# Reordering the head of the stream and the count bursts in a one-hot recommender layer

## The chip, the cores and the metric

One core of one Trainium2 chip runs the kernel. Its engines are TensorE (PE, with PEld for its weight loads), VectorE (DVE), ScalarE (ACT), GpSimd (POOL) and SyncE (SP), which issues the DMAs here. Each has its own queue of instructions, worked off in order, and they meet at semaphores. The metric is the device time of one execution in microseconds (us).

## The reference

1024 rows of 100 ids in 0 to 5000. Each row becomes a multi-hot vector over 5000 items (an id that occurs twice counts once; id 5000 is dropped), followed by two linear layers in float32:

```python
B, M, N, D, C = (1024, 100, 5000, 256, 625)
bipr = jnp.zeros((b, n + 1), jnp.float32)
bipr = bipr.at[jnp.arange(b)[:, None], x].set(1.0)
bipr = bipr[:, :-1]
h = bipr @ W1.T + b1
return h @ W2.T + b2
```

## The kernel before

The batch is cut into 8 tiles of 128 rows. For each tile t:

1. *Digits.* VectorE cuts each id into a low digit (7 bits) and a high digit (0 to 39) with four small operations (`cut`, L186). The digits are widened to pairs in bf16 (`widen`): by ScalarE in `widen_tile` (L282), or, for tiles 1 and 2 in the kernel before, by VectorE (L252, L254).
2. *One-hots.* VectorE compares the digits with a ramp (`one_hot`, L201). From tile 1 on a tile has three blocks: rows 0 to 64, 64 to 96 and 96 to 128. There is one buffer, `hot`, for all tiles, so a block waits until the tile before has been counted that far.
3. *Counts.* For each of the 128 rows one small matmul (128 low digits x 40 high digits, L357) counts the ids. A count burst is 32 rows, `count(t, n)` with n = 0 to 3; its results go to three PSUM banks, 11, 11 and 10 rows.
4. *Bits.* ScalarE takes the sign of each bank (L299), three instructions per burst, and writes the tile's multi-hot as `bits`.
5. *First layer.* 40 matmuls (k = 0 to 39), each with the bits of all 128 rows as weights and a high and a low part of W1 side by side as 512 columns (L374; L390 for tile 0). The first of them waits for the bits of the whole tile (L368). Both halves of the sum are in `acc`: ScalarE copies the first half (`take_high`, L304), VectorE adds the second (`add_halves`, L219) and so gets h.
6. *Second layer.* TensorE transposes h (`transpose_h`), ScalarE adds b1 (`take_hT`), TensorE multiplies by W2 in 8 matmuls (`second_layer`), VectorE adds b2 (`finish`), SP stores.

W1 arrives in 10 chunks of 4 k each. ScalarE writes each chunk's high part (`split_high`), GpSimd subtracts to get the low part (`split_low`). Chunk 9 is used whole, in full float32, by tile 0, straight from where it landed (L385).

The order on each engine is written out by hand. On TensorE, after the counts and the first layer of tile 0 with the counts of tile 1 between its chunks (L420 to L434), a loop over t (L436) runs the 40 matmuls of tile t+1 and puts between them the four bursts of tile t+2, the transposes of tile t and its second layer. `HI_BEFORE` says how many of the 40 are done ahead of each burst: 20, 27, 31 and 35, so 5 stand behind the last burst. The next turn begins with the first layer of the tile that was just counted. VectorE's loop (L261) runs per turn the one-hots of tile t+2, the sum h of tile t, the digits of tile t+3 and `finish(t)`; ScalarE's loop (L337) `take_high(t)`, then the four bursts of signs with `take_hT` behind the first and `widen_tile(t+3)` behind the second.

Of the kernel before, what the change touches and what calls it, by code (L numbers as in the profile page):

```python
# [29 lines left out]
WHOLE_CHUNKS = [9]  # L30


HI_BEFORE = [20, 27, 31, 35]
WARM_UP = 14
KEEP_WARM = 8

assert len(HI_BEFORE) == BURSTS and TILES % 2 == 0
assert CHUNK_HI * CHUNKS == HI and 11 * HI <= BANK


# [10 lines left out]
def recommender(nc, ids, w1, b1, w2, b2, out):  # L51
# [4 lines left out]
    with ExitStack() as ctx:  # L56
# [127 lines left out]
        @block.vector  # L184
        def _(dve):
            def cut(t, wrap, x_new, low, high):  # L186

                x = ids_i[:, rows_of(t)]
                if t > 0:
                    dve.wait_ge(digits_int, t)  # L190
                nc.vector.tensor_scalar(wrap, x, 0.0, float(N_IDS + 1), ALU.is_lt, ALU.mult).then_inc(vec_chain, 1)
                dve.wait_ge(vec_chain, 3 * t + 1)
                nc.vector.tensor_tensor(x_new, x, wrap, ALU.add).then_inc(vec_chain, 1)
                dve.wait_ge(vec_chain, 3 * t + 2)
                nc.vector.tensor_scalar(low, x_new, LO - 1, None, ALU.bitwise_and).then_inc(vec_chain, 1)
                nc.vector.tensor_scalar(high, x_new, LO_BITS, None, ALU.arith_shift_right).then_inc(digits_int, 1)  # L196

            def cut_past_gpsimd(t):
                cut(t, wrap_psum, id_psum, lows_i[:, rows_of(t)], ids_i[:, rows_of(t)])

            def one_hot(t, n):  # L201
                lo, hi = blocks_of(t)[n]
                if t > 0:
                    if n == 0 and t > 2:
                        dve.wait_ge(digits_ready, t - 2)

                    dve.wait_ge(counted, (t - 1) * COUNT_STEPS + hi // 32 * COUNT_SLOTS)
                rows = slice(t * TILE + lo, t * TILE + hi)
                for digits, at, width in ((lows, 0, LO), (highs, LO, HI)):
                    if t == 0 and n == 0 and digits is highs:  # L210
                        dve.wait_ge(highs_first, 1)
                    last = nc.vector.tensor_tensor(  # L212
                        hot[:, lo:hi, at:at + width].rearrange("m b (v w) -> m b v w", w=2),
                        digits[:, rows, :].unsqueeze(2).broadcast_to([IDS, hi - lo, width // 2, 2]),
                        digit_psum[0:IDS, 0:width].rearrange("m (v w) -> m v w", w=2).unsqueeze(1)
                        .broadcast_to([IDS, hi - lo, width // 2, 2]), ALU.is_equal)
                last.then_inc(hot_ready, 1)

            def add_halves(t):  # L219
                half = t % 2  # L220
                dve.wait_ge(h_high_ready, t + 1)
                if t > 0:
                    dve.wait_ge(hT_in_psum, t)
                nc.vector.tensor_tensor(h[:, :], acc[:, half * BANK + D:half * BANK + 2 * D], h_high[:, :], ALU.add)\  # L224
                    .then_inc(h_ready, 1)

            def finish(t):
                dve.wait_ge(fin_ready, t + 1)
                if t >= 2:
                    dve.wait_ge(y_stored[t % 2], (t // 2) * 16)  # L230
                nc.vector.tensor_tensor(y[:, t % 2, :], fin[:, 0:CLASSES], b2_s[:, :], ALU.add)\  # L231
                    .then_inc(y_ready, 1)

            dve.wait_ge(const_made, 1)
            nc.vector.tensor_copy(digit_bank[:, 0:LO // 2].bitcast(i32), digit[:, :].bitcast(i32))\
                .then_inc(digit_in_psum, 1)
            dve.wait_ge(ids_landed[0], 16)

            first_low, first_high = lows_i[:, rows_of(0)], ids_i[:, rows_of(0)]
            cut(0, first_low.bitcast(f32), first_high, first_low, first_high)  # L240
            dve.wait_ge(digit_in_psum, 1)
            dve.wait_ge(vec_chain, 3)
            widen(nc.vector.tensor_copy, lows, first_low, 0).then_inc(lows_first, 1)
            dve.wait_ge(lows_first, 1)
            for n in range(len(FIRST_BLOCKS)):
                one_hot(0, n)
            dve.wait_ge(ids_landed[1], 16)
            for t in range(1, 3):

                cut(t, wrap_psum, id_psum, low_psum, id_psum)  # L250
                dve.wait_ge(vec_chain, 3 * t + 3)
                widen(nc.vector.tensor_copy, lows, low_psum, t).then_inc(lows_first, 1)  # L252
                dve.wait_ge(digits_int, t + 1)
                widen(nc.vector.tensor_copy, highs, id_psum, t).then_inc(highs_first, 1)  # L254
                dve.wait_ge(lows_first, t + 1)
                dve.wait_ge(highs_first, t + 1)
                if t == 1:
                    for n in range(len(BLOCKS)):
                        one_hot(1, n)
            dve.wait_ge(small_landed, 3 * 16)  # L260
            for t in range(TILES - 1):  # L261

                if t + 2 < TILES:
                    one_hot(t + 2, 0)
                add_halves(t)
                if t + 3 < TILES:
                    cut_past_gpsimd(t + 3)
                if t + 2 < TILES:
                    one_hot(t + 2, 1)
                    one_hot(t + 2, 2)  # L270
                    finish(t)
            add_halves(TILES - 1)
            finish(TILES - 2)
            dve.wait_ge(y_stored[1], (TILES // 2 - 1) * 16)
            for part, (lo, hi) in enumerate(BANKS_OF_CLASSES):
                dve.wait_ge(fin_ready, TILES + part)  # L276
                nc.vector.tensor_tensor(y[:, 1, lo:hi], fin_last[:, lo:hi], b2_s[:, lo:hi], ALU.add)\  # L277
                    .then_inc(y_ready, 1)

        @block.scalar  # L280
        def _(act):
# [51 lines left out]
                split_high(c)  # L333
            for burst in range(BURSTS):
                burst_to_bits(1, burst)
            act.wait_ge(small_landed, 3 * 16)
            for t in range(TILES):  # L337
                take_high(t)
                for burst in range(BURSTS):
                    if t + 2 < TILES:  # L340
                        burst_to_bits(t + 2, burst)
                    if burst == 0:
                        take_hT(t)
                    if burst == 1 and t + 3 < TILES:
                        widen_tile(t + 3)

        @block.tensor
        def _(pe):
# [28 lines left out]
                if hi == HI:  # L377
                    last.then_inc(acc_ready, 1)

            def first_tile(c, last_one=False):  # L380
                for k in range(c * CHUNK_HI, (c + 1) * CHUNK_HI):
                    if c in WHOLE_CHUNKS:
                        if k % CHUNK_HI == 0:
                            pe.wait_ge(w_landed[c], 16)
                        last = nc.tensor.matmul(acc[:, 0:D], bits[:, 0, k, :].bitcast(f32), w1_s[:, k, :],  # L385
                                                start=False, stop=False)
                    else:
                        if k % CHUNK_HI == 0:
                            pe.wait_ge(w_low_ready, c + 1)
                        last = nc.tensor.matmul(acc[:, 0:BANK], bits[:, 0, k, :],  # L390
                                                w_parts[:, k].rearrange("p x d -> p (x d)"), start=(k == 0),
                                                stop=(last_one and (k + 1) % CHUNK_HI == 0))
                if c in WHOLE_CHUNKS:
                    last.then_inc(w1_used, 1)
                elif last_one:
                    last.then_inc(acc_ready, 1)
# [27 lines left out]
            pe.wait_ge(bits_ready, COUNT_STEPS)  # L424
            for c in range(6):
                first_tile(c)
            count(1, 0)
            first_tile(9)
            count(1, 1)
            first_tile(6)  # L430
            count(1, 2)
            first_tile(7)
            count(1, 3)
            first_tile(8, last_one=True)  # L434
            pe.wait_ge(small_landed, 3 * 16)
            for t in range(TILES - 2):  # L436
                done = 0
                for n, before in enumerate(HI_BEFORE):
                    first_layer(t + 1, done, before)
                    done = before  # L440
                    if n == 1:
                        second_layer(t)
                    count(t + 2, n)
                    if n == 0:
                        transpose_h(t)
                first_layer(t + 1, done, HI)

# [39 lines left out]
```

## Time and profile before

| | |
|---|---|
| time, median of 3 runs | 142.02 us (142.02 to 142.34) |
| the profiled execution: its time | 142.34 us |
| its span from first to last instruction | 140.5 us |
| PE busy (share of the span) | 134.0 us (95%) |
| DVE, ACT, POOL busy | 111.9, 65.8 and 24.4 us |
| granted TensorE clock, all 40 slices of the span | 9, which stands for 90% of full speed or more |
| chain that ended last, share by engine | PE 71%, DVE 5% |
| first layer of tiles 1 to 7 (L374) | 280 matmuls, 399 ns busy each |
| one-hots (L212) | 25 + 25 instructions, 71.9 + 25.0 us |

Times are read from the start of the span. Matmuls are pipelined: the busy time of one (399 ns) overlaps the next, so the pace of a stretch is read from the starts of what follows it, not from busy times. In a timeline a line is a merged stretch of equal instructions, and the time that it lasts reaches to the modelled end of its last one.

### The profile page before, as it was taken

What the parts mean: (1) busy time and instruction counts of PE and PEld (TensorE: products, weight loads), DVE (VectorE), ACT (ScalarE), POOL (GpSimd) and SP (SyncE); (2) the same over time, 40 slices, a digit from 0 to 9 for tenths busy, and PEclk for the clock granted to TensorE, in tenths of its full rate; (3) what the DMA queues carried; (4) which work ended last, traced back from release to release, by engine and by line L of the source; (5) the groups of instructions that cost most, each with busy time, mean ns of one, the idle gap of its engine ahead of it and who ended that gap; (6) DMA issues with size and microseconds to landing.
All of it is one profiled execution on the core that took longest, in us unless ns stands there. A gap on an engine that the chain in (4) does not pass through costs nothing.

```text
span 140.5 us, 3408 instructions
## 1 busy us (share of the span) xinstructions
PE 134.0 (95%) x1504; PEld 107.0 (76%) x1504; DVE 111.9 (80%) x105; ACT 65.8 (47%) x142; POOL 24.4 (17%) x17
## 2 busy tenths in 40 slices
PE   5999799999899999999999999999999999999990
PEld 5999678878667887878778886788687877888740
DVE  2999999999999999799987999699969994010122
ACT  3488897571319504670538141841476053710210
POOL 2169999980000000000000000000000000000000
PEclk9999999999999999999999999999999999999999
DMA  2999993000000200110002000200020000100004
GB/s 71 368 314 305 350 367 117 0 5 0 0 0 8 92 0 5 41 54 0 0 0 96 0 0 5 91 5 0 0 91 5 0 0 20 75 0 5 0 27 155
DMA packets 7242, 9.39 MB, mean 67 GB/s; under 512 B 628, under 2 KB 5848, under 8 KB 7228
## 3 DMA queue, kind: packets, MB, share of 16 engines
q1 hardware_dynamic: 7228, 9.17, 19.8%
q8 instruction: 12, 0.20, 0.6%
q14 instruction: 2, 0.02, 0.1%
HBM read 6.61 MB, written 2.56 MB: 65 GB/s over the span
## 4 chain that ended last, share of the span: by engine, by line
PE 71%; DVE 5%; issue 0%; DVEq 0%
PE acc L374 44%; PE counts L357 14%; PE fin L406 11%; DVE hot L212 4%; PE acc L401 1%; PE counts L406 1%; DVE y L277 0%; DVEq L56 0%; DVEq L276 0%
## 5 line engine op out<-in xcount | busy, mean ns | idle before, releaser
L212 DVE TENSOR_TENSOR hot<-lows,digit_bank 100x4096 bf16<-100x4096 bf16 (+1 forms) x25 | 71.9, 2878 | 5.2 <-ACT highs L284 5.0
L374 PE MATMUL acc<-w_parts,bits 128*128 128x512 f32 x280 | 70.5, 399 | 0.0
L299 ACT ACTIVATE bits<-counts 128x440 fp32r<-128x440 f32 (+1 forms) x96 | 44.7, 546 | 53.0 <-PE counts L357 53.0
L374 PEld LDWEIGHTS acc<-w_parts,bits 128*128 128x128 f32 x280 | 50.3, 188 | 10.1 <-issue 0.4
L357 PEld LDWEIGHTS counts<-hot 100*128 100x128 bf16 x1024 | 28.7, 96 | 7.3 <-issue 5.1
L357 PE MATMUL counts<-hot 100*128 100x40 bf16 x1024 | 31.3, 180 | 0.6 <-DVE hot L212 0.4
L212 DVE TENSOR_TENSOR hot<-highs,digit_bank 100x1280 bf16<-100x1280 bf16 (+1 forms) x25 | 25.0, 998 | 0.0
L175 POOL TENSOR_TENSOR w_parts<-w_place,w_parts 128x1024 fp32r<-128x1024 f32 x10 | 23.5, 2383 | 5.8 <-ACT w_parts L291 5.8
L406 PE MATMUL fin<-w_s,hT 128*128 128x512 f32 (+1 forms) x56 | 16.4, 432 | 0.0
L224 DVE TENSOR_TENSOR h<-acc,h_high 128x256 f32<-128x256 f32 x8 | 3.3, 418 | 14.3 <-ACT h_high L308 14.3
L406 PEld LDWEIGHTS fin<-w_s,hT 128*128 128x128 f32 x56 | 9.3, 190 | 6.4 <-issue 5.8
L363 PE MATMUL fin<-ident 128*128 128x128 f32 x76 | 11.5, 317 | 1.7 <-POOL ident L168 1.7
L363 PEld LDWEIGHTS fin<-ident 128*128 128x128 f32 x76 | 10.8, 228 | 1.7 <-POOL ident L168 1.7
L291 ACT ACTIVATE w_parts<-w_place 128x1024 fp32r<-128x1024 f32 x10 | 10.3, 1068 | 1.7 <-DMA w_place<-w 1.7
L390 PE MATMUL acc<-w_parts,bits 128*128 128x512 f32 x36 | 9.3, 402 | 0.9 <-ACT bits L299 0.9
L314 ACT ACTIVATE hT<-acc,b_s 128x128 f32<-128x128 f32 x16 | 5.1, 376 | 7.1 <-PE acc L401 7.1
L390 PEld LDWEIGHTS acc<-w_parts,bits 128*128 128x128 f32 x36 | 6.4, 188 | 2.2 <-ACT bits L299 1.0
L231 DVE TENSOR_TENSOR y<-fin,b_s 128x625 f32<-128x625 f32 x7 | 5.6, 802 | 2.4 <-PE fin L406 2.4
L308 ACT ACTIVATE h_high<-acc 128x256 f32<-128x256 f32 x8 | 3.1, 385 | 4.9 <-PE acc L374 4.7
L284 ACT ACTIVATE highs<-ids_i 100x256 bf16<-100x256 int32 x6 | 2.6, 428 | 1.6 <-DVE ids_i L196 1.6
L401 PE MATMUL acc<-ident,h 128*128 128x128 f32 x16 | 3.3, 286 | 0.0
L406 PEld LDWEIGHTS counts<-w_s,hT 128*128 128x128 f32 x8 | 1.3, 190 | 1.6 <-issue 1.0
(28 smaller groups left out, 24.2 us busy)
## 6 DMA issues: line engine op xcount, KB each, us to landing
w_place<-w SPq DMA_DIRECT2D x10, 512.0 KB, 9.8
out<-y SPq DMA_DIRECT2D x7, 312.5 KB, 2.5
w_s<-w SPq DMA_DIRECT2D x1, 625.0 KB, 8.3
ids_i<-ids SPq DMA_DIRECT2D x1, 350.0 KB
b_s<-b SPq DMA_DIRECT2D x1, 312.5 KB, 7.6
out<-y SPq DMA_DIRECT2D x1, 256.0 KB, 2.0
out<-y SPq DMA_DIRECT2D x1, 56.5 KB, 2.0
ids_i<-ids SPq DMA_DIRECT2D x1, 50.0 KB
```

Source lines behind the costliest of these rows:

```text
L175: nc.gpsimd.tensor_tensor(w_parts[:, chunk(c), 1, :], w1_s[:, chunk(c), :], w_parts[:, chunk(c), 0, :].bitcast(f32), ALU.subtract)\
L212: last = nc.vector.tensor_tensor(hot[:, lo:hi, at:at + width].rearrange("m b (v w) -> m b v w", w=2), digits[:, rows, :].unsqueeze(2).broa ...
L231: nc.vector.tensor_tensor(y[:, t % 2, :], fin[:, 0:CLASSES], b2_s[:, :], ALU.add)\
L291: nc.scalar.activation(w_parts[:, chunk(c), 0, :], w1_s[:, chunk(c), :], ACT.Copy)\
L299: nc.scalar.activation(bits[:, t % 2, :, lo:hi], counts[:, step % COUNT_SLOTS, 0:(hi - lo) * HI].rearrange("p (b k) -> p k b", k=HI), ACT. ...
L314: last = nc.scalar.activation(hT[:, t % 2, c, :], hT_psum[t % 2][:, c, :], ACT.Identity, bias=b1_s[:, c:c + 1])
L357: last = nc.tensor.matmul(counts[:, step % COUNT_SLOTS, (r - lo) * HI:(r - lo + 1) * HI], hot[:, r, 0:LO], hot[:, r, LO:LO + HI], start=Tr ...
L363: nc.tensor.matmul(fin[:, 0:P], ident[:, :], ident[:, :], start=True, stop=True)
L374: last = nc.tensor.matmul(acc[:, half * BANK:(half + 1) * BANK], bits[:, half, k, :], w_parts[:, k].rearrange("p x d -> p (x d)"), start=( ...
L390: last = nc.tensor.matmul(acc[:, 0:BANK], bits[:, 0, k, :], w_parts[:, k].rearrange("p x d -> p (x d)"), start=(k == 0), stop=(last_one an ...
L401: last = nc.tensor.transpose(hT_psum[t % 2][:, c, :], h[:, c * P:(c + 1) * P], ident[:, :])
L406: return nc.tensor.matmul(to[:, lo:hi], hT[:, t % 2, c, :], w2_s[:, c, lo:hi], start=(c == 0), stop=(c == D_HALVES - 1))
```

## The change

The last count bursts and the second layer of a turn are put at other places among the first layer's matmuls (`HI_BEFORE`), the first turn of the loop gets a list and an order of its own (`FIRST_HI_BEFORE`, with the transposes behind 16 matmuls and the second layer behind 22). In the head of the stream the whole chunk 9 moves ahead of the first count of tile 1, and chunk 8 is cut in two around the last one. The digits of tile 2 are widened by ScalarE instead of VectorE, and in the first turn `add_halves(0)` stands ahead of the first one-hots instead of behind them, and `take_hT(0)` ahead of the signs.

```diff
@@ -30,11 +30,12 @@
 WHOLE_CHUNKS = [9]
 
 
-HI_BEFORE = [20, 27, 31, 35]
+FIRST_HI_BEFORE = [26, 29, 34, 39]
+HI_BEFORE = [24, 31, 35, 38]
 WARM_UP = 14
 KEEP_WARM = 8
 
-assert len(HI_BEFORE) == BURSTS and TILES % 2 == 0
+assert len(HI_BEFORE) == len(FIRST_HI_BEFORE) == BURSTS and TILES % 2 == 0
 assert CHUNK_HI * CHUNKS == HI and 11 * HI <= BANK
 
 
@@ -201,8 +202,8 @@
             def one_hot(t, n):
                 lo, hi = blocks_of(t)[n]
                 if t > 0:
-                    if n == 0 and t > 2:
-                        dve.wait_ge(digits_ready, t - 2)
+                    if n == 0 and t > 1:
+                        dve.wait_ge(digits_ready, t - 1)
 
                     dve.wait_ge(counted, (t - 1) * COUNT_STEPS + hi // 32 * COUNT_SLOTS)
                 rows = slice(t * TILE + lo, t * TILE + hi)
@@ -245,24 +246,26 @@
             for n in range(len(FIRST_BLOCKS)):
                 one_hot(0, n)
             dve.wait_ge(ids_landed[1], 16)
-            for t in range(1, 3):
-
-                cut(t, wrap_psum, id_psum, low_psum, id_psum)
-                dve.wait_ge(vec_chain, 3 * t + 3)
-                widen(nc.vector.tensor_copy, lows, low_psum, t).then_inc(lows_first, 1)
-                dve.wait_ge(digits_int, t + 1)
-                widen(nc.vector.tensor_copy, highs, id_psum, t).then_inc(highs_first, 1)
-                dve.wait_ge(lows_first, t + 1)
-                dve.wait_ge(highs_first, t + 1)
-                if t == 1:
-                    for n in range(len(BLOCKS)):
-                        one_hot(1, n)
+
+            cut(1, wrap_psum, id_psum, low_psum, id_psum)
+            dve.wait_ge(vec_chain, 6)
+            widen(nc.vector.tensor_copy, lows, low_psum, 1).then_inc(lows_first, 1)
+            dve.wait_ge(digits_int, 2)
+            widen(nc.vector.tensor_copy, highs, id_psum, 1).then_inc(highs_first, 1)
+            dve.wait_ge(lows_first, 2)
+            dve.wait_ge(highs_first, 2)
+            for n in range(len(BLOCKS)):
+                one_hot(1, n)
+            cut_past_gpsimd(2)
             dve.wait_ge(small_landed, 3 * 16)
             for t in range(TILES - 1):
 
+                if t == 0:
+                    add_halves(t)
                 if t + 2 < TILES:
                     one_hot(t + 2, 0)
-                add_halves(t)
+                if t > 0:
+                    add_halves(t)
                 if t + 3 < TILES:
                     cut_past_gpsimd(t + 3)
                 if t + 2 < TILES:
@@ -333,13 +336,16 @@
                 split_high(c)
             for burst in range(BURSTS):
                 burst_to_bits(1, burst)
+            widen_tile(2)
             act.wait_ge(small_landed, 3 * 16)
             for t in range(TILES):
                 take_high(t)
+                if t == 0:
+                    take_hT(t)
                 for burst in range(BURSTS):
                     if t + 2 < TILES:
                         burst_to_bits(t + 2, burst)
-                    if burst == 0:
+                    if burst == 0 and t > 0:
                         take_hT(t)
                     if burst == 1 and t + 3 < TILES:
                         widen_tile(t + 3)
@@ -377,8 +383,8 @@
                 if hi == HI:
                     last.then_inc(acc_ready, 1)
 
-            def first_tile(c, last_one=False):
-                for k in range(c * CHUNK_HI, (c + 1) * CHUNK_HI):
+            def first_tile(c, parts=range(CHUNK_HI), last_one=False):
+                for k in range(c * CHUNK_HI + parts[0], c * CHUNK_HI + parts[-1] + 1):
                     if c in WHOLE_CHUNKS:
                         if k % CHUNK_HI == 0:
                             pe.wait_ge(w_landed[c], 16)
@@ -424,24 +430,31 @@
             pe.wait_ge(bits_ready, COUNT_STEPS)
             for c in range(6):
                 first_tile(c)
+            first_tile(9)
             count(1, 0)
-            first_tile(9)
+            first_tile(6)
             count(1, 1)
-            first_tile(6)
+            first_tile(7)
             count(1, 2)
-            first_tile(7)
+            first_tile(8, range(0, 2))
             count(1, 3)
-            first_tile(8, last_one=True)
+            first_tile(8, range(2, 4), last_one=True)
             pe.wait_ge(small_landed, 3 * 16)
             for t in range(TILES - 2):
                 done = 0
-                for n, before in enumerate(HI_BEFORE):
+                if t == 0:
+                    first_layer(t + 1, 0, 16)
+                    transpose_h(t)
+                    first_layer(t + 1, 16, 22)
+                    second_layer(t)
+                    done = 22
+                for n, before in enumerate(FIRST_HI_BEFORE if t == 0 else HI_BEFORE):
                     first_layer(t + 1, done, before)
                     done = before
-                    if n == 1:
+                    if n == 1 and t > 0:
                         second_layer(t)
                     count(t + 2, n)
-                    if n == 0:
+                    if n == 0 and t > 0:
                         transpose_h(t)
                 first_layer(t + 1, done, HI)
 
```

## Rows read from the trace of the kernel before

**Rows 1.** Busy time by stage: stretch, its length, busy time of each engine, granted clock.

```profile
16.75:17.70 0.95, 0.02 (x1) 0.02 (x1) 0.86 (x4) 0.95 (x4) 0.95 (x2) 1.00 1.10 346
47.50:62.70 15.20, 15.20 (x180) 11.96 (x180) 14.22 (x13) 6.96 (x17) 0.00 (x0) 1.00 0.06 24
```

**Rows 2.** Waits of TensorE: who waited for whom, us in all, times, longest.

```profile
PE counts L357 <- DVE hot L212: 0.4, 1, 0.4
```

**Rows 3.** Timeline of TensorE at the start: start, length, engine, line, what, xcount.

```profile
17.68 5.78 PE L390 MATMUL acc<-w_parts,bits 128*128 128x512 f32 x24 [0.94 <-ACT bits L299]
23.39 0.98 PE L357 MATMUL counts<-hot 100*128 100x40 bf16 x32
...
26.84 1.17 PE L390 MATMUL acc<-w_parts,bits 128*128 128x512 f32 x4
27.86 0.98 PE L357 MATMUL counts<-hot 100*128 100x40 bf16 x32
...
29.70 0.98 PE L357 MATMUL counts<-hot 100*128 100x40 bf16 x32
30.52 1.17 PE L390 MATMUL acc<-w_parts,bits 128*128 128x512 f32 x4
31.67 4.77 PE L374 MATMUL acc<-w_parts,bits 128*128 128x512 f32 x20
36.88 0.98 PE L357 MATMUL counts<-hot 100*128 100x40 bf16 x32 [0.43 <-DVE hot L212]
```

**Rows 4.** Timeline of ScalarE, tiles 1 and 2.

```profile
22.11 1.06 ACT L291 ACTIVATE w_parts<-w_place 128x1024 fp32r<-128x1024 f32 x1 [0.35 <-DMA w_place<-w]
...
30.18 1.39 ACT L299 ACTIVATE bits<-counts 128x440 fp32r<-128x440 f32 x3 [0.44 <-PE counts L357]
31.80 0.39 ACT L308 ACTIVATE h_high<-acc 128x256 f32<-128x256 f32 x1 [0.22 <-PE acc L390]
...
38.62 0.64 ACT L314 ACTIVATE hT<-acc,b_s 128x128 f32<-128x128 f32 x2
...
43.48 0.42 ACT L284 ACTIVATE lows<-lows_i 100x256 bf16<-100x256 int32 x1
...
44.08 1.40 ACT L299 ACTIVATE bits<-counts 128x440 fp32r<-128x440 f32 x3
45.87 1.40 ACT L299 ACTIVATE bits<-counts 128x440 fp32r<-128x440 f32 x3 [0.39 <-PE counts L357]
```

**Rows 5.** Timeline of TensorE, the joint between tiles 1 and 2.

```profile
45.39 0.98 PE L357 MATMUL counts<-hot 100*128 100x40 bf16 x32
46.21 5.95 PE L374 MATMUL acc<-w_parts,bits 128*128 128x512 f32 x25
52.01 0.98 PE L357 MATMUL counts<-hot 100*128 100x40 bf16 x32
52.83 0.42 PE L401 MATMUL acc<-ident,h 128*128 128x128 f32 x2
```

**Rows 6.** Timeline of GpSimd: the low parts of chunks 1 to 9.

```profile
9.87 21.11 POOL L175 TENSOR_TENSOR w_parts<-w_place,w_parts 128x1024 fp32r<-128x1024 f32 x9 [1.14 <-ACT w_parts L291]
```

**Rows 7.** Timeline of VectorE: digits and one-hots of tile 2, first sum.

```profile
30.17 0.41 DVE L134 CAST lows<-digit_bank 100x256 bf16<-100x256 int32 x1
...
31.00 4.42 DVE L212 TENSOR_TENSOR hot<-lows,digit_bank 100x8192 bf16<-100x8192 bf16 x1
35.34 1.48 DVE L212 TENSOR_TENSOR hot<-highs,digit_bank 100x2560 bf16<-100x2560 bf16 x1
36.74 0.42 DVE L224 TENSOR_TENSOR h<-acc,h_high 128x256 f32<-128x256 f32 x1
37.07 0.28 DVE L191 TENSOR_SCALAR digit_bank<-ids_i 100x128 f32<-100x128 int32 x1
...
38.12 2.28 DVE L212 TENSOR_TENSOR hot<-lows,digit_bank 100x4096 bf16<-100x4096 bf16 x1
...
41.05 2.28 DVE L212 TENSOR_TENSOR hot<-lows,digit_bank 100x4096 bf16<-100x4096 bf16 x1
```

## The prediction

> **What bounds the kernel now.** I read the busy time by stage first, then the waits of TensorE, and then the timelines of TensorE, ScalarE and VectorE around the places that the diff moves. In the table of stages the reader is to see that from the second tile on TensorE is busy for the whole of a tile's period, 15.20 of 15.20 us [rows 1]. In the list of waits one wait of TensorE behind VectorE stands, 0.4 us in all, at the first count of tile 2 [rows 2]. So the steady part has no wait to win back; what can be won lies in the start, and what can be lost is any wait put into TensorE's stream, because that stream sets the end.
>
> The number that decides is a lag. I call it the joint: the first matmul of `first_layer(t+1)` needs the bits of all 128 rows of that tile, and the last quarter of them comes from the last count burst of the tile, which TensorE issued shortly before. In the timeline the last burst of tile 1 starts at 29.70; the three signs of ScalarE start 0.48 later, at 30.18, and end at 31.57; the first matmul of the layer starts at 31.67 [rows 3, 4]. So the lag from burst to matmul is 0.48 + 1.39 + 0.10 = 1.97 us. For tile 2 it is the same: burst 45.39, signs 45.87 to 47.27 [rows 4, 5], so 47.37.
>
> What covers it is the burst itself (29.70 to 30.52, 0.82 us) and the matmuls behind it. A stretch of 4 such matmuls takes 1.02 us (26.84 to 27.86) [rows 3], one of 25 takes 5.80 (46.21 to 52.01) [rows 5]: 4.78/21 = 0.228 each and 0.11 once per stretch. The cover of n matmuls is therefore 0.82 + 0.11 + 0.228n:
> n = 5 gives 2.07, just over 1.97, and the 25 matmuls across that joint show no gap [rows 5];
> n = 4 gives 1.84, 0.13 short, and there the trace shows it: 30.52 + 1.02 = 31.54, but the matmul starts at 31.67 [rows 3].
> The kernel now stands 0.1 us from a wait at every tile.
>
> **The change part by part.**
>
> *The start.* The whole chunk goes ahead of the first count of tile 1. Its weights have landed when ScalarE starts on them, 22.11 [rows 4], before 23.25, where TensorE now wants them. The 24 matmuls ahead need 0.11 + 5.46 = 5.57 us but took 5.71 (17.68 to 23.39), as the count waited for its one-hots [rows 3]: 0.14 us goes. Chunks 6, 7 and 8 are wanted 0.96 us earlier (8 at 29.56 instead of 30.52 [rows 3]); GpSimd's nine subtractions take 2.35 each from 9.87 [rows 6], so chunk 8 is there at 28.63 and 7 at 26.28: hidden, with 0.9 us to spare. Counts 1 to 3 all come later than before, so their one-hots are there. Chunk 8 is cut: two of its matmuls (0.11 + 0.46 = 0.57) go ahead of the last count, two stay behind. The last burst starts at 29.70 - 0.14 + 0.57 = 30.13, and the joint puts the first layer at 30.13 + 1.97 = 32.10 instead of 31.67: **+0.43**. (Its cover is 0.82 + 0.11 + 0.46 = 1.39 instead of 1.84.)
>
> *Tile 2's digits.* VectorE loses two widenings (30.17 to 31.00, 0.83 us [rows 7]), ScalarE gets them as two copies, 0.60 us (43.48 to 44.08 [rows 4]), queued behind the signs of tile 1. VectorE gets two waits: `add_halves(0)`, now first, waits for `take_high(0)`, queued behind those copies, and the one-hots of tile 2 are queued behind `add_halves(0)`. ScalarE: signs end at 30.13 + 0.48 + 1.39 = 32.00, copies 32.60, `take_high` 0.39 [rows 4] to 32.99. VectorE: sum at 33.03, then 0.33 until its next instruction (36.74 to 37.07), block 0 of the one-hots 5.74 (31.00 to 36.74) until 39.10, or 39.2 with the drain [rows 7]. That is 2.3 us later than now, 36.82, and only the new TensorE order covers it.
>
> *Tile 0's turn of the loop on TensorE.* The first count waits until 26 matmuls are done instead of 20. Now the layer reaches the count at 31.67 + 0.11 + 4.55 = 36.33 and runs it at 36.88 [rows 3]: **-0.55** goes. The transposes and the second layer are moved off the counts, so five further matmul stretches follow the first one of the turn up to its last count instead of three: two stretch starts more, **+0.22**. The last count of tile 2 starts with 39 matmuls done instead of 35, so at 45.39 + 4 x 0.228 + 0.43 - 0.55 + 0.22 = 46.40. Counted back (three bursts of 0.82, stretches of 3, 5 and 5 matmuls, 0.79 + 1.25 + 1.25) the first count is at 40.65, 1.4 us after its one-hots. The other blocks: cut 1.05 (37.07 to 38.12), 2.93 each (38.12 to 41.05) [rows 7], so the last is done at 39.10 + 1.05 + 5.86 + 0.08 = 46.09, 0.3 us ahead of its count. The sum h is there by 33.5, the transposes come at 32.10 + 3.75 = 35.85. They take 0.42 with their drain [rows 5], the two bias steps behind them 0.64 [rows 4], and TensorE comes to the second layer 1.6 us after the first of them starts: no wait. If the 0.3 us cover of the last block is gone, what it misses is added to the time.
>
> *The joint behind tile 0's turn.* 39 matmuls before the last count leave one behind it: cover 0.82 + 0.11 + 0.23 = 1.16, so 1.97 - 1.16 = 0.81 us of waiting. Behind a wait a stretch starts anew, 0.11: **+0.92**. Everything on TensorE is queued behind that matmul, and nothing of it can go ahead.
>
> *The other turns.* 38 instead of 35 leave two: cover 1.39, wait 0.58, with the new start **0.69**. The layers of tiles 3 to 7 each start behind such a joint: 5 x 0.69 = **+3.45**. The other numbers of the list shift work by 3 or 4 matmuls inside a turn that has no wait, so they win nothing. The three signs per burst stay apart: the last two bursts start 3 matmuls apart instead of 4, 0.82 + 0.79 = 1.61, over the 1.40 that a burst takes on ScalarE [rows 4]. The last tile's transposes go back by 4 matmuls and keep 9 behind them (0.11 + 2.05 = 2.16 us) over 0.42 + 0.64 [rows 4, 5]: nothing. SP's stores and GpSimd's queue are not passed by anything else.
>
> *Sum:* 0.43 - 0.55 + 0.22 + 0.92 + 3.45 = **+4.47**. The profiled execution took 142.34 (span 140.5 and 1.84 around it), so 146.8; that execution is the slowest of the three shown, and on the median of 142.02 it is 146.5. I take 146.6.
>
> *What the sum doesn't know.* The lag at a joint has been read only while the stream was full or nearly so. Lower end: no lag is ever paid beyond what n = 4 showed, 0.13 at each of the six joints, 0.8 instead of 4.37. Upper end: each joint also pays the drain of the burst in front of it, 0.98 - 0.82 = 0.16 [rows 3], 1.0 more in all. I take the value in between that the linear cover gives, since the one joint that was short (n = 4) fell on that line.
>
> Does the clock of TensorE hold over such gaps? In the one gap of that kind, 16.75 to 17.70, TensorE was busy 0.02 us, and the granted clock was 1.00 [rows 1], the 2.4 GHz level; the 24 matmuls behind it ran at the full rate [rows 3]. The Trainium skill, "TensorE: Matmul & The Clock Gate", section "A second HAM failure mode: psum-queue depth-cycling", says otherwise for one kernel: there short idles between groups of matmuls made the clock swing between its two levels. The single gap in this trace doesn't bear it out, though seven of them, one a tile, are not in it.
>
> **The rivals.**
>
> *The joints cost nothing* (the other side). If ScalarE's last signs came within 1.16 to 1.39 us of the burst, the covers would do, and what is left is: the first layer at 30.13 + 1.39 = 31.52 instead of 31.67, -0.15, then -0.55 + 0.22. Sum -0.48: 141.9, or 141.5 on the median. It decides from a lag under 1.39. For it: in the steady part TensorE has no wait, so its trace doesn't say by itself how much room there is. Against it: the lag is 1.97 twice, and 1.39 of it are three signs one behind the other, which no order of TensorE shortens.
>
> *The last one-hots of tile 2 come late.* They are 0.3 us ahead of their count. Were `take_high(0)` 0.6 us later (the two copies and the signs without any overlap, or a slow read), VectorE would miss it by 0.3: 147.1 instead of 146.8, and on from there nothing, since each later tile is 0.7 us longer for VectorE too. For it: VectorE stands idle from 30.2 to 33.0 and everything after rests on that one wait. Against it: I have already counted ScalarE's parts end to end.
>
> *The clock falls at the joints.* At 1.2 GHz a matmul takes twice its 0.228: 24 matmuls of six first stretches, 6 x 5.5 = 33 us more, about 180. For it nothing in this trace speaks but the number of gaps; against it the gap of 0.95 us at the full clock [rows 1].
>
> **How the numbers follow.** Forecast 0.86, own range 146.0 to 147.2 (0.1 either way per joint). Joints for nothing 0.04; one-hots late 0.08; clock 0.02. The range 145.4 to 147.6 goes down by a third of the way to the lower end, for joints that cost less than the line, and up over the late one-hots and the drains. Under 0.3% (0.4 us) such a kernel can't be told from no change: faster 0.03, same 0.02, slower 0.95.
>
> **What would show it.** Right: TensorE waits for ScalarE's bits at the head of L374's stretch in every turn, about 0.6 us each and 0.8 in front of tile 2, the period of a turn 15.85 instead of 15.15; no wait for one-hots at the first count of tile 2; VectorE's first sum near 33.0. Wrong: no gap at the joints, a period still near 15.2, or gaps ended by VectorE.

## The result and the profile after

The changed kernel takes 146.19 us (median; 146.16 to 146.53) against 142.15 for the kernel before on the same chip: a ratio of 1.0289, 95% interval 1.0268 to 1.031. The profiled execution took 146.37 us with a span of 144.6, against 142.34 and 140.5: +4.0, where the sum said +4.47.

TensorE's list of waits (who waited for whom, us in all, times, longest) has a new first row, and the wait for VectorE of [rows 2] is gone:

```profile
PE acc L380 <- ACT bits L302: 2.5, 6, 0.6
PE fin L369 <- POOL ident L169: 1.7, 1, 1.7
PE acc L396 <- ACT bits L302: 0.9, 1, 0.9
PE acc L380 <- issue: 0.4, 1, 0.4
```

L380 is the first layer (L374 before), L396 tile 0's own. Six waits for the bits, one in front of each of tiles 2 to 7, and the one called "issue" in front of tile 1 (time in which the engine waited for nothing that the profile shows). The rows of `fin` and of L396 belong to the start of the kernel and are as before.

The timeline of TensorE (start, length, line, what; in brackets the idle time ahead) shows where they stand:

```profile
30.09 0.98 PE L363 MATMUL counts<-hot 100*128 100x40 bf16 x32
30.92 0.71 PE L396 MATMUL acc<-w_parts,bits 128*128 128x512 f32 x2
32.06 3.91 PE L380 MATMUL acc<-w_parts,bits 128*128 128x512 f32 x16 [0.43 <-issue]
...
46.26 0.98 PE L363 MATMUL counts<-hot 100*128 100x40 bf16 x32
47.08 0.47 PE L380 MATMUL acc<-w_parts,bits 128*128 128x512 f32 x1
48.18 5.78 PE L380 MATMUL acc<-w_parts,bits 128*128 128x512 f32 x24 [0.62 <-ACT bits L302]
53.79 0.98 PE L363 MATMUL counts<-hot 100*128 100x40 bf16 x32
...
62.09 0.98 PE L363 MATMUL counts<-hot 100*128 100x40 bf16 x32
62.91 0.71 PE L380 MATMUL acc<-w_parts,bits 128*128 128x512 f32 x2
64.00 5.74 PE L380 MATMUL acc<-w_parts,bits 128*128 128x512 f32 x24 [0.38 <-ACT bits L302]
69.59 0.98 PE L363 MATMUL counts<-hot 100*128 100x40 bf16 x32
...
79.80 5.74 PE L380 MATMUL acc<-w_parts,bits 128*128 128x512 f32 x24 [0.38 <-ACT bits L302]
...
95.60 5.74 PE L380 MATMUL acc<-w_parts,bits 128*128 128x512 f32 x24 [0.38 <-ACT bits L302]
```

The reader is to see a pattern of three rows: a burst of 32 small matmuls (46.26, 62.09), one or two big ones behind it (x1, x2), and then a new stretch of 24 with a wait in its bracket. In [rows 5] the same place is one unbroken stretch of 25. The stretches begin at 64.00, 79.80 and 95.60: a turn takes 15.80 us. Before it took 15.15 (46.21 in [rows 5], and 61.36 one turn later in the same timeline).

The brackets understate these waits. Two matmuls behind 62.91 need 0.11 + 0.46 us, so the next could start at 63.48; it starts at 64.00, 0.52 later, and the bracket says 0.38. It counts from the modelled end of the matmul before (62.91 + 0.71 = 63.62), which lies 0.14 later. A wait shorter than that stands in no bracket and no list, so below the starts decide.

On ScalarE (first fence) the signs of the burst of 62.09 run right up to the restart, and on VectorE (second fence) the first sum and the last one-hots of tile 2 lie as forecast:

```profile
31.83 0.42 ACT L287 ACTIVATE lows<-lows_i 100x256 bf16<-100x256 int32 x1
...
32.45 0.39 ACT L311 ACTIVATE h_high<-acc 128x256 f32<-128x256 f32 x1
...
62.57 1.38 ACT L302 ACTIVATE bits<-counts 128x440 fp32r<-128x440 f32 x3 [0.17 <-PE counts L363]
```

```profile
32.94 0.42 DVE L225 TENSOR_TENSOR h<-acc,h_high 128x256 f32<-128x256 f32 x1 [2.65 <-ACT h_high L311]
...
37.61 1.48 DVE L213 TENSOR_TENSOR hot<-highs,digit_bank 100x2560 bf16<-100x2560 bf16 x1
...
45.19 0.82 DVE L213 TENSOR_TENSOR hot<-highs,digit_bank 100x1280 bf16<-100x1280 bf16 x1
```

The signs that begin at 62.57, 0.48 after their burst, end at 63.95, and the matmul starts at 64.00. `take_high(0)` (32.45) stands behind tile 2's copies (31.83); `add_halves(0)` follows at 32.94 (forecast 33.03). The last one-hots of tile 2 are done at 45.19 + 0.82 = 46.01 (46.09), 0.25 us ahead of their count.

By stage, the columns as in [rows 1]:

```profile
64.00:79.80 15.80, 15.42 (x178) 11.89 (x178) 13.81 (x13) 6.82 (x18) 0.00 (x0) 1.00 0.06 21
```

TensorE is busy 15.42 of 15.80 us where it was busy all the time, and the granted clock stays at 1.00.

### The profile page after: what moved, and what is told of

Read it like the earlier page. It is cut to its first block, busy times and chain, and to the rows that moved or that the text cites. A ratio compares the mean times of both kernels' runs of the same rounds, so it can differ in the third digit from the quotient of the medians.

```text
span 144.6 us, 3408 instructions
## 1 busy us (share of the span) xinstructions
PE 135.8 (94%) x1504; PEld 107.3 (74%) x1504; DVE 111.6 (77%) x103; ACT 65.8 (45%) x144; POOL 24.4 (17%) x17
## 4 chain that ended last, share of the span: by engine, by line
PE 80%; DVE 8%; ACT 5%; issue 3%; DMA 1%; DVEq 0%; ACTq 0%
PE acc L380 45%; PE counts L363 14%; PE fin L412 10%; DVE hot L213 7%; PE acc L396 6%; ACT bits L302 5%; PE acc L407 1%; DMA ids_i<-ids 1%; PE counts L412 1%; PE acc L391 1%; DVE y L280 0%; DVE lows L135 0%; DVE ids_i L194 0%; DVE lows_i L192 0%; DVE lows_i L196 0%
## 5 line engine op out<-in xcount | busy, mean ns | idle before, releaser
L380 PE MATMUL acc<-w_parts,bits 128*128 128x512 f32 x280 | 72.7, 402 | 3.0 <-ACT bits L302 2.5
L380 PEld LDWEIGHTS acc<-w_parts,bits 128*128 128x128 f32 x280 | 50.0, 188 | 14.7 <-ACT bits L302 5.0
L369 PE MATMUL fin<-ident 128*128 128x128 f32 x76 | 12.0, 326 | 1.7 <-POOL ident L169 1.7
L369 PEld LDWEIGHTS fin<-ident 128*128 128x128 f32 x76 | 11.3, 237 | 1.7 <-POOL ident L169 1.7
L396 PE MATMUL acc<-w_parts,bits 128*128 128x512 f32 x36 | 9.5, 404 | 0.9 <-ACT bits L302 0.9
L396 PEld LDWEIGHTS acc<-w_parts,bits 128*128 128x128 f32 x36 | 6.4, 188 | 2.1 <-ACT bits L302 1.0
L287 ACT ACTIVATE lows<-lows_i 100x256 bf16<-100x256 int32 x6 | 2.6, 427 | 0.0
```

Source lines behind the costliest of these rows:

```text
L287: copy = lambda to, ints: nc.scalar.activation(to, ints, ACT.Copy)
L369: nc.tensor.matmul(fin[:, 0:P], ident[:, :], ident[:, :], start=True, stop=True)
L380: last = nc.tensor.matmul(acc[:, half * BANK:(half + 1) * BANK], bits[:, half, k, :], w_parts[:, k].rearrange("p x d -> p (x d)"), start=( ...
L396: last = nc.tensor.matmul(acc[:, 0:BANK], bits[:, 0, k, :], w_parts[:, k].rearrange("p x d -> p (x d)"), start=(k == 0), stop=(last_one an ...
```

## The experiments

The theory: what is lost is the part of the lag (the joint of the prediction), from the last burst through ScalarE's signs to the next layer, that too few matmuls cover. Rivals: the moved second layer and the extra stretches of the first turn; a lower pace after gaps; VectorE's late one-hots.

**The old list put back into the changed kernel.**

```diff
-HI_BEFORE = [24, 31, 35, 38]
+HI_BEFORE = [20, 27, 31, 35]
```

> The changed kernel with the four numbers of the turns after the first put back to 20, 27, 31 and 35; the new head, the first turn's own order and ScalarE's widening stay. Theory (uncovered bits): with 5 matmuls behind the last burst the cover is 2.07 us, over the lag of 1.91 that the trace after shows, so the five waits before tiles 3 to 7 go, 5 x 0.64 = 3.2 us: 146.2 - 3.2 = 143.0. The wait before tile 2 stays. Rival (the loss comes from moving the second layer and the transposes and from more stretch starts in the first turn): under 0.6 us comes back, about 145.7. Rival (a lower pace after gaps): between the two.

Measured: 143.05 us (ratio to the kernel before 1.0066, 1.0051 to 1.0081), so 3.1 of the 4.0 us come back. In its list of waits one wait for bits is left, that in front of tile 2:

```profile
PE acc L380 <- ACT bits L302: 0.6, 1, 0.6
PE acc L380 <- issue: 0.4, 1, 0.4
```

So the four numbers of the later turns are the greater part of the cost. Of the 0.96 us that stay, 0.75 stand by the first count behind tile 2's joint (52.76 in its timeline, 52.01 in [rows 5]).

**The new list alone in the kernel before.**

```diff
-HI_BEFORE = [20, 27, 31, 35]
+HI_BEFORE = [24, 31, 35, 38]
```

> The kernel before with 24, 31, 35 and 38 in place of 20, 27, 31 and 35, for all turns, and nothing else of the change. Theory (uncovered bits): six waits, before tiles 2 to 7, 0.52 us each plus 0.11 for a new stretch start, +3.8 us; the wait of 0.55 us at the first count of tile 2 goes, since 24 matmuls end at 37.2, after its one-hots at 36.9: 142.15 + 3.8 - 0.55 = 145.4. Rival (the head and the first turn's order are the cost): near 142.0.

Measured: 145.51 us (1.0244, 1.0229 to 1.0259). The list does it by itself, without head, first turn or widening; the waits for bits are again six, now of one size, and in the timeline of TensorE the first count of tile 2 has none in front of it:

```profile
PE acc L374 <- ACT bits L299: 2.3, 6, 0.4
```

```profile
31.60 5.70 PE L374 MATMUL acc<-w_parts,bits 128*128 128x512 f32 x24
37.15 0.98 PE L357 MATMUL counts<-hot 100*128 100x40 bf16 x32
...
47.36 5.74 PE L374 MATMUL acc<-w_parts,bits 128*128 128x512 f32 x24 [0.38 <-ACT bits L299]
```

The stretch of 24 from 31.60 runs into the count at 37.15, and the next layer, at 47.36, has its wait for the bits.

**Only the last number: 36, and 37 in a kernel of its own.**

```diff
-HI_BEFORE = [20, 27, 31, 35]
+HI_BEFORE = [20, 27, 31, 36]
```

> The kernel before with 36 in place of 35 as the last of the four numbers, so that 4 matmuls stand behind the last burst of every turn. Theory (uncovered bits, lag 1.91 us, and a new stretch start of 0.11 after a wait): 1.91 - 1.84 = 0.07, with the start 0.18, six times: 142.1 + 1.1 = 143.2. Rival (the wait alone costs, no new start): 142.5. Rival (the lag is 1.97 here as before tile 1): 143.5.

> The same with 37, so that 3 matmuls stand behind the last burst. Theory: 1.91 - 1.61 = 0.30, with the new start 0.41, six times: 142.1 + 2.5 = 144.6. Without the start 143.9; with a lag of 1.97 144.9. From 36 to 37 all of them have 6 x 0.23 = 1.4 us.

Measured: 143.56 us (1.0102, 1.0087 to 1.0117) and 144.87 us (1.0196, 1.0181 to 1.0211). Of the forecasts the times are nearest to those with a lag of 1.97. The timeline of the kernel with 37 speaks against that reason:

```profile
52.33 0.98 PE L357 MATMUL counts<-hot 100*128 100x40 bf16 x32
...
61.32 0.98 PE L357 MATMUL counts<-hot 100*128 100x40 bf16 x32
62.14 0.94 PE L374 MATMUL acc<-w_parts,bits 128*128 128x512 f32 x3
63.24 4.84 PE L374 MATMUL acc<-w_parts,bits 128*128 128x512 f32 x20 [0.16 <-ACT bits L299]
67.92 0.98 PE L357 MATMUL counts<-hot 100*128 100x40 bf16 x32
```

Burst 61.32, restart 63.24: a lag of 1.92. The 1.97 is therefore not the reason, and what the theory had too small is the cost of the new start. The turn, 52.33 to 67.92, takes 15.59, 0.44 longer than before; with 36 it takes 15.36, 0.21 longer:

```profile
46.37 5.96 PE L374 MATMUL acc<-w_parts,bits 128*128 128x512 f32 x24
52.17 0.98 PE L357 MATMUL counts<-hot 100*128 100x40 bf16 x32
...
67.53 0.98 PE L357 MATMUL counts<-hot 100*128 100x40 bf16 x32
```

With 36 no wait for bits is listed at a joint, as it is too short for that; the stretch of 24 across tile 2's joint shows it, 5.80 us (46.37 to 52.17) where 24 matmuls need 0.11 + 5.47.

Six times 0.44 and 0.21 are 2.64 and 1.26, inside both intervals (2.57 to 3.00 and 1.24 to 1.66 us). So 0.21, 0.44 and (with two matmuls behind, 15.80) 0.65 us per turn: each matmul that is moved ahead of the last burst costs about 0.22 us, one matmul's time. With a lag of 1.91 and no cost of a new start the line would stand at 0.07, 0.30 and 0.52; the 0.13 to 0.14 between is put down to the new stretch start (0.11 in the prediction).

**Short signs.**

```diff
                 lo, hi = STEPS[step]
+                if t >= 2 and step >= COUNT_STEPS - COUNT_SLOTS:
+                    hi = lo + 1
```

> The changed kernel in which, for tiles 2 to 7, the three sign steps of the last burst write one row each instead of 11, 11 and 10; the bits of the other 29 rows are not renewed (that part of the computation is left out), and nothing else moves. Theory (the lag is made of ScalarE's three signs): with short signs the last of them follows the end of the burst, and the lag falls from 1.91 to about 1.3 us, under the cover of 1.39 with two matmuls: the waits before tiles 3 to 7 go, and before tile 2 about 0.6 of 0.87 us: 146.2 - 3.2 - 0.6 = 142.4. Rival (the wait is for something else, such as the release of the accumulator or the drain of TensorE's own work): 146.2, unchanged.

Measured: 142.61 us (1.0036, 1.0021 to 1.005). The kernel leaves out the signs of 29 of the last 32 rows of tiles 2 to 7. The order of TensorE's work is that of the changed kernel, with two matmuls behind each last burst of the later turns, yet no wait for bits is listed in front of tiles 2 to 7. The three signs of a burst on ScalarE, and TensorE at the same place:

```profile
61.78 0.77 ACT L304 ACTIVATE bits<-counts 128x40 fp32r<-128x40 f32 x3 [0.17 <-PE counts L365]
```

```profile
46.12 0.98 PE L365 MATMUL counts<-hot 100*128 100x40 bf16 x32
46.95 6.21 PE L382 MATMUL acc<-w_parts,bits 128*128 128x512 f32 x25
53.00 0.98 PE L365 MATMUL counts<-hot 100*128 100x40 bf16 x32
...
61.30 0.98 PE L365 MATMUL counts<-hot 100*128 100x40 bf16 x32
62.12 6.24 PE L382 MATMUL acc<-w_parts,bits 128*128 128x512 f32 x26
68.20 0.98 PE L365 MATMUL counts<-hot 100*128 100x40 bf16 x32
```

The signs take 0.77 us instead of 1.38, and the matmuls behind each burst run through as one stretch: of 25 behind 46.12 (the one left and 24 of the next tile), of 26 behind 61.30. The starts agree: the turn takes 15.20 us (53.00 to 68.20) instead of 15.80, and 15.15 before the change. So the length of ScalarE's signs decides whether a joint waits. The release of the accumulator and the drain of TensorE's own work, which this kernel leaves as they were, do not cause the wait. The stretch of 25 at 46.95 takes 6.05 us instead of 5.80, the part that was expected to stay in front of tile 2.

**The new head alone.**

```diff
+            first_tile(9)
             count(1, 0)
-            first_tile(9)
...
+            first_tile(8, range(0, 2))
             count(1, 3)
-            first_tile(8, last_one=True)
+            first_tile(8, range(2, 4), last_one=True)
```

> The kernel before with the new head alone (chunk 9 ahead of the first count of tile 1, chunk 8 cut in two). Theory: the first layer of tile 1 starts 0.39 us later, at 32.06, but the first count of tile 2 waits for VectorE until 36.88 in either kernel, so what is lost ahead of it is hidden: 142.15, within 0.1. Rival (each of TensorE's delays adds up, as in the sum of the prediction): 142.5.

Chunks 6 and 7 each move up one place in between. Measured: 142.21 us (1.0005, 0.9996 to 1.0015): no difference is shown. TensorE's timeline:

```profile
30.14 0.98 PE L357 MATMUL counts<-hot 100*128 100x40 bf16 x32
...
32.11 4.78 PE L374 MATMUL acc<-w_parts,bits 128*128 128x512 f32 x20 [0.43 <-issue]
37.00 0.98 PE L357 MATMUL counts<-hot 100*128 100x40 bf16 x32
```

The layer of tile 1 starts at 32.11, 0.44 later than in [rows 3], and the first count of tile 2 at 37.00, 0.12 later. The lost cover is real, and the old wait for VectorE pays for it: the count stands 0.14 us behind the start of VectorE's next instruction in both kernels (36.86 in this one's timeline of VectorE, 36.74 in [rows 7]).

**The first turn with 35 as well.**

```diff
-FIRST_HI_BEFORE = [26, 29, 34, 39]
-HI_BEFORE = [24, 31, 35, 38]
+FIRST_HI_BEFORE = [26, 29, 32, 35]
+HI_BEFORE = [20, 27, 31, 35]
```

> The changed kernel with 20, 27, 31 and 35 for the later turns and 26, 29, 32 and 35 for the first. Theory: the wait before tile 2 goes, 0.87 us with its new start, but the last burst of tile 2 is now wanted at 46.26 - 0.91 = 45.35, and its one-hots are done at 46.01: a wait for VectorE of 0.7 us stands in its place. Against the 143.05 of the run with the first turn's list kept: 142.9. Rival (the one-hots have room, VectorE's place in the first turn costs nothing): 142.2.

Measured: 142.87 us (1.006, 1.0041 to 1.0079), and the 143.05 of the first experiment lies inside the interval.

```profile
46.02 0.98 PE L363 MATMUL counts<-hot 100*128 100x40 bf16 x32 [0.60 <-DVE hot L213]
46.84 5.95 PE L380 MATMUL acc<-w_parts,bits 128*128 128x512 f32 x25
```

The wait for bits in front of tile 2 is gone, 46.84 is one stretch of 25, and in its place the burst of 46.02 has waited 0.60 us for VectorE. With tile 2's one-hots behind `add_halves(0)`, and that behind ScalarE's copies, each of these two lists pays, one at the joint and one at the burst.

**One wait instead of several.**

```diff
             first_tile(9)
+            pe.wait_ge(small_landed, 3 * 16)
             count(1, 0)
...
+            pe.wait_ge(w_low_ready, CHUNKS - 1)
             first_tile(8, range(2, 4), last_one=True)
-            pe.wait_ge(small_landed, 3 * 16)
...
-                    if t == 1 and k % CHUNK_HI == 0:
+                    if t == 1 and k == (CHUNKS - 1) * CHUNK_HI:
```

> The changed kernel in which TensorE's waits for the small tensors and for the low parts of the first nine chunks stand earlier, so that before the first matmul of tile 1's layer it has one wait alone, the one for the bits. Question: why the lag is 1.97 us before tile 1 and 1.91 before the later tiles. If the further waits that TensorE works off there are the cause, the lag before tile 1 falls to about 1.91 and the layer starts 0.05 us earlier after its burst; if not, it stays at 1.97. The time moves by no more than that.

TensorE's timeline in front of tile 1:

```profile
30.19 0.98 PE L363 MATMUL counts<-hot 100*128 100x40 bf16 x32
...
32.12 3.93 PE L380 MATMUL acc<-w_parts,bits 128*128 128x512 f32 x16 [0.38 <-ACT bits L302]
```

The lag is 1.93 instead of 1.97, and the idle time now has ScalarE's bits as its releaser instead of "issue". That points to the further waits that TensorE works off there. It rests on one execution (146.38 us) and 0.04 us: a hint, no more.

**Only what the old wait offers.** Two kernels from the one before: with a first list alone, and with another head as well.

```diff
+FIRST_HI_BEFORE = [23, 29, 32, 35]
...
-                for n, before in enumerate(HI_BEFORE):
+                for n, before in enumerate(FIRST_HI_BEFORE if t == 0 else HI_BEFORE):
```

> The kernel before with a list of its own for the first turn alone, 23, 29, 32 and 35, and nothing else of the change: 5 matmuls stay behind every last burst, and the first count of tile 2 stands behind 23 matmuls, which end at 31.67 + 0.11 + 5.24 = 37.02, just after its one-hots (36.82). Theory: the wait of 0.55 us goes, no joint is left short: 142.1 - 0.5 = 141.6. Rival (that wait is made up for by the waits behind it, in ScalarE's hT for instance, which gets 6 matmuls of cover instead of 7): 142.1.

Measured: 141.71 us (0.9969, 0.9958 to 0.9981), faster than both kernels; against the kernel before it is 0.4 us.

```profile
31.57 5.50 PE L375 MATMUL acc<-w_parts,bits 128*128 128x512 f32 x23
36.91 0.98 PE L358 MATMUL counts<-hot 100*128 100x40 bf16 x32
```

The 23 matmuls run into the first count of tile 2, and TensorE has no wait for VectorE or for the bits of tiles 1 to 7 in its list. The second one also has this head:

```diff
-            count(1, 0)
             first_tile(9)
+            count(1, 0)
+            first_tile(6, range(0, 3))
             count(1, 1)
-            first_tile(6)
+            first_tile(6, range(3, 4))
+            first_tile(7, range(0, 1))
             count(1, 2)
-            first_tile(7)
+            first_tile(7, range(1, 3))
             count(1, 3)
+            first_tile(7, range(3, 4))
             first_tile(8, last_one=True)
```

> The same with another head: chunk 9 ahead of the first count of tile 1, and the counts 3, 2 and 2 matmuls apart, so that 5 matmuls (the last of chunk 7 and the whole of chunk 8) stand behind the last burst of tile 1. Theory: that burst starts near 29.4, the first layer of tile 1 needs its bits at 31.4 and comes at 31.5 instead of 31.67 without a wait, and the 23 matmuls end at 36.85, as the one-hots: another 0.15 us, 141.4. Rival (bursts 1.4 us apart make ScalarE's three signs of 1.3 us queue, so that the lag grows to about 2.1 us): 141.6, as without the new head.

Measured: 141.50 us (0.9955, 0.9941 to 0.9968).

```profile
29.41 0.98 PE L358 MATMUL counts<-hot 100*128 100x40 bf16 x32
30.24 1.40 PE L391 MATMUL acc<-w_parts,bits 128*128 128x512 f32 x5
31.48 5.40 PE L375 MATMUL acc<-w_parts,bits 128*128 128x512 f32 x23
36.94 0.98 PE L358 MATMUL counts<-hot 100*128 100x40 bf16 x32
```

The last burst of tile 1 starts at 29.41 and the layer at 31.48, without a wait, as expected. The first count of tile 2 still comes at 36.94 (36.88 in [rows 3]): VectorE's one-hots hold it again, 0.14 us ahead of it as in the kernel before (its next instruction starts at 36.80; with the first list alone the count comes 0.29 behind it, at 36.91 after 36.62, and is not held). The two kernels' intervals overlap; that the head adds anything is not shown.

## Why the prediction was right, and where its terms missed

- *The later turns.* Right in mechanism, a little too dear: +0.65 us per turn instead of 0.69, 3.25 instead of 3.45 in all.
- *The joint behind tile 0's turn.* The matmul could have started 1.16 after its burst, at 47.42, and started at 48.18: 0.76 instead of 0.81, and the 24 behind it took 5.61 where 0.11 + 5.46 was reckoned. That is 0.91 in all, where 0.92 was forecast: the wait was taken too long and the new start too short, so the agreement is in part luck.
- *The mis-sized terms* are the lag and the new start. I took 1.97 us from the head of the stream for all tiles; it is 1.97 there (30.09 to 32.06) and 1.91 to 1.92 before the later tiles (46.26 to 48.18, 62.09 to 64.00). Over six joints that made the sum 0.3 us too high. "For tile 2 it is the same" was worked out, not read: in the kernel before no wait stood there, so no row could show the end of the lag. The new start, 0.13 to 0.15 instead of 0.11, gives 0.1 of this back.
- *The rest of the 0.4 us* by which the sum was too high: the joints make up 0.2 of it, and the last burst of tile 2, which stood at 46.26 and not at 46.40, another 0.14. What is left, about 0.1, stays open; differences of that size lie between executions of one head of the stream too.
- *The start.* +0.39 (32.06 against 31.67) instead of +0.43. The kernels above that keep the old head start this layer between 31.55 and 31.67, so a few hundredths decide nothing here.
- *Tile 0's turn.* The old wait is gone; the last burst of tile 2 starts at 46.26 instead of the forecast 46.40. Moved work and start together left it where 4 more matmuls would have put it, 46.30.
- *Tile 2's digits.* Within 0.1 us at each point; the later one-hots were covered, with 0.25 us to spare instead of 0.3.
- *The bounds.* Neither end came: each joint was paid, and the drain of the burst was not paid on top. The reason given for the middle was weak, though: the joint that "fell on that line" (n = 4) is the one from which the 1.97 was read, so it had to. The series of 36, 37 and 38 is what shows the line.
- *Joints for nothing* fell: the waits at tiles 3 to 7 came, and went only where the old list put the cover back or the signs were cut short.
- *One-hots late* did not happen, but it was near: moving the burst ahead by four matmuls brought exactly that wait.
- *The clock.* The granted clock stayed at 1.00 over gaps of 0.38 us (64.00 to 79.80) and 0.62 us (46.26 to 48.18), and the stretch of 24 behind a gap (64.00 to 69.59, 5.59) goes at the old pace. The swing that the Trainium skill tells of ("TensorE: Matmul & The Clock Gate", "A second HAM failure mode: psum-queue depth-cycling") is not seen with one such gap per turn.

## What to carry to other kernels

In a stream that one engine runs without a gap, count what lies between each producer and the consumer behind it: how many instructions of the stream cover the round trip over the other engine. A stage may stand with no wait and no room either, as here at 0.1 us; then every instruction moved out of that cover costs its full time, once per turn, plus a new start (0.21, 0.44 and 0.65 us per turn for one, two and three matmuls here). And a wait that the trace shows (0.55 us by the starts, at the first count of tile 2) can be taken away by itself, with a list for that turn, without touching the turns that have none.

## What the runs showed of the hardware

A stretch of big matmuls behind small ones costs 0.11 us more than its number of matmuls (4 in 1.02 us, 25 in 5.80, which makes 0.228 for each further one), and a restart after a wait costs about as much, 0.13 to 0.14 by the series of 36, 37 and 38. In the one execution with fewer waits in front of the first layer of tile 1 that layer started 0.04 us earlier after its burst. The ScalarE steps of 128x40 elements still took 0.77 us for three, where those of 128x440 and 128x400 took 1.38: with a tenth of the elements more than half of the time stays.
